# Scatters of slot rows in pairs that each wait for a score of attention, with new places for every piece of the attention stage

**Profile.** The page is one execution under the profiler, slowest core; times in us unless marked ns, Lnnn a source line. Parts: engine busy times, 40 slices in busy tenths (PEclk is TensorE's granted clock), DMA queues, the critical chain, the costliest instruction groups (busy, mean ns, idle before and its releaser), DMA issues. The chain is left out here.

```text
span 1086.1 us, 30251 instructions
## 1 busy us (share of the span) xinstructions
PE 854.8 (79%) x10693; PEld 589.8 (54%) x10693; DVE 868.4 (80%) x1919; ACT 630.5 (58%) x1303; POOL 545.1 (50%) x497
## 2 busy tenths in 40 slices
PE   0168999999998879979999999603999999999100
PEld 0025555556565446545556657402899999998100
DVE  3389999999989988999988896664877787777266
ACT  1067657657766637727666774232877877788100
POOL 1554434454412221167876667420688888878300
PEclk9979999999999989989999999955999999999655
DMA  2697785596554021207665354467889888873499
GB/s 63 173 240 183 201 198 145 149 240 165 130 139 99 2 59 33 67 21 211 186 187 158 113 171 139 130 224 177 169 189 196 174 199 180 190 169 104 144 413 375
DMA packets 250720, 176.64 MB, mean 163 GB/s; under 512 B 171609, under 2 KB 231487, under 8 KB 250576
## 3 DMA queue, kind: packets, MB, share of 16 engines
q1 hardware_dynamic: 234064, 128.28, 48.6%
q0 software_dynamic: 13056, 33.84, 9.4%
q10 hardware_dynamic: 3456, 12.58, 2.9%
HBM read 60.80 MB, written 80.25 MB: 130 GB/s over the span
## 5 line engine op out<-in xcount | busy, mean ns | idle before, releaser
L546 DVE SCALAR_TENSOR_TENSOR acc<-pre,taps,acc 128x512 f32<-128x512 f32 x288 | 234.5, 855 | 1.0
L1023 PE MATMUL bank<-xT,wh 128*128 128x512 f16 x512 | 158.7, 400 | 37.3 <-DMA xT<-xrows_hl 29.4
L1352 POOL DMA_INDIRECT y_tok<-ys,dest x144 | 146.6, 1018 | 40.0 <-issue 35.2
L981 POOL DMA_INDIRECT xsort<-xpair,slots x128 | 131.5, 1027 | 44.7 <-issue 44.1
L1415 ACT ACTIVATE gl<-tb,be,g 128x128 f32<-128x128 f32 x288 | 108.2, 456 | 48.9 <-PE tb L1391 48.8
L609 DVE TENSOR_TENSOR sc<-sbank,causal 128x512 f32<-128x512 f32 x128 | 87.7, 685 | 31.5 <-ACT sc L832 21.4
L1081 PE MATMUL sbank<-qt,km 32*128 32x128 f32 (+1 forms) x2048 | 87.9, 286 | 29.3 <-DVE sc L609 27.5
L832 ACT ACTIVATE sc<-sbank 128x256 f32<-128x256 f32 x128 | 48.9, 382 | 95.7 <-PE sbank L1081 94.1
L1023 PEld LDWEIGHTS bank<-xT,wh 128*128 128x128 f16 x512 | 45.4, 101 | 105.1 <-DMA xT<-xrows_hl 29.7
L1081 PEld LDWEIGHTS sbank<-qt,km 32*128 32x128 f32 x2048 | 70.3, 188 | 56.8 <-DVE sc L609 31.5
L1458 DVE BATCH_NORM_STATS2 st<-hb 128x6 f32<-128x256 f32 x144 | 54.9, 423 | 50.1 <-PE hb L1375 49.1
(11 more groups left out here) (208 smaller groups left out, 2197.1 us busy)
## 6 DMA issues: line engine op xcount, KB each, us to landing
xsort<-blank SPq DMA_DIRECT2D x16, 1170.0 KB, 9.0
xs<-in_x SPq DMA_DIRECT2D x16, 512.0 KB, 5.1
xrows_hl<-xhl SPq DMA_DIRECT2D x16, 512.0 KB, 8.7
xa<-in_x SPq DMA_DIRECT2D x16, 512.0 KB
attn_rows<-at SPq DMA_DIRECT2D x16, 512.0 KB
xpair<-xrows_hl SPq DMA_DIRECT2D x16, 512.0 KB, 5.0
stage<-in_w SPq DMA_DIRECT2D x16, 512.0 KB, 4.7
resident<-attn_rows SPq DMA_DIRECT2D x16, 512.0 KB
```

The costliest lines, as they stand in the source:

```text
L546: ins = v.scalar_tensor_tensor(out=y, in0=pre[:, blk, :, j:j + P], scalar=taps[:, blk, j:j + 1], in1=y, op0=ALU.mult, op1=ALU.add)
L981: pool.indirect_dma_start(out=xsort, out_offset=bass.IndirectOffsetOnAxis(ap=slots[:, s, g * B + b:g * B + b + 1], axis=0), in_=xpair[g % ...
L1023: last = mm(bank(name, i)[:], w[:, m, h, o * P:(o + 1) * P], x[:, part + h, :], start=n == 0, stop=n == 5)
L1352: pool.indirect_dma_start(out=y_tok, out_offset=bass.IndirectOffsetOnAxis(ap=dest[:, 2 * u + k:2 * u + k + 1], axis=0), in_=ys[u % 4][:, k ...
```

**Starting point.**

| what | before |
|---|---|
| time, median of 3 runs (lowest to highest) | 1086.64 us (1086.46 to 1086.92) |
| the profiled execution's own time, and its span | 1087.94 us, span 1086.1 us |
| busy, share of the span: TensorE, VectorE, ScalarE, GpSimd | 79%, 80%, 58%, 50% |
| issues of the scatter, GpSimd | 128, 131.5 us busy, 1027 ns mean |
| blank rows, SyncE's transfers | 16 of 1170 KB, 9.0 us from issue to landing |
| normalised rows, SyncE's transfers | 16 of 512 KB, 8.7 us from issue to landing |
| DMA queues, share of 16 engines: q1, q0 | 48.6%, 9.4% |

**Task.**

```python
x = L0_attn_hidden_states                       # (4, 2048, 256), f32
xn = _layernorm(x, axis=-1)
x = x + _L0_attn_ref(xn, ...) + _L0_ffn_ref(xn, ...)

# attention: q, k, v from projections, short_conv (4 taps), silu, l2norm of q and k
def step(W, chunk):
    inter = einsum('bqhk,bhkv->bqhv', q_c, W)
    intra = einsum('bhqk,bkhv->bqhv', einsum('bqhd,bkhd->bhqk', q_c, k_c) * mask, v_c)
    return W + einsum('bchk,bchv->bhkv', k_c, v_c), inter + intra
# then a layernorm per head, a gate (x @ Wg.T) and the projection Wo

# experts
probs = softmax(x_flat @ Wr + br)
topk_w, topk_idx = top_k(probs, 2); topk_w /= sum(topk_w)
h = gelu(_layernorm(x_flat @ W1[e] + b1[e]) * g1[e] + be1[e])
y = sum over the two experts e of topk_w * (h @ W2[e] + b2[e])
```

**Change tried.** The scatter of a chunk, before two pieces of four indirect transfers, becomes four pieces of two. Each piece has a further wait: piece k of chunk g waits for the score number 64 + 4g + k of attention, counted from the first of step 0 with 8 a step, so that the first piece waits for the first score of step 8, and the last for the last score of step 15. The strides of the four pieces are 6.5, as before. All places are new. Seen from an engine's own order, the larger moves are these: the blank rows stand, on SyncE, 80 places behind the loads of the same number and not 21; on VectorE the scan of the ranks stands ahead of the state update (`raw`) of step 9 and not behind it, and the scan, the base and the two slot pieces are spread over 23 places and not 8.

```diff
+PACE = 64
-STRIDE = {... 'pair': 6.5, 'tail': 6.5, 'scat0': 6.5, 'scat1': 6.5}
+STRIDE = {... 'pair': 6.5, 'tail': 6.5, 'scat0': 6.5, 'scat1': 6.5, 'scat2': 6.5, 'scat3': 6.5}
 PLACE = {
-    'pe': {'s0': -93.87, 'o0': -89.18, ... 'p0': -114.94, ... 'wo0': -54.8, 'wo1': -51.6, ...
-    'dve': {'m0': -85.38, ... 'raw': -82.33, ... 'r_max': 19.3, ... 'r_key1': 37.86, 'r_wts': 54.4, 'r_scan': 64.72, 'r_base': 66.49, 'r_slot0': 70.42, 'r_slot1': 72.98, ...
-    'act': {... 'at0': -41.4, 'at1': -37.59, ...
-    'pool': {'root': -73.47, 'normal': -66.98, 'low': -59.55, 'state': -18.57, 'res': 16.14, 'r_shift': 76.46, ... 'r_off0': 114.71, 'r_off1': 114.9, 'r_off2': 115.06, 'r_mine0': 121.81, 'r_mine1': 125.8, 'scat0': 127.0, 'scat1': 129.81},
-    'sp': {'load': -116.17, 'rows': -95.01, 'route': -93.89, 'att': -94.43, 'out': -17.52, 'blank': -95.42, 'xa': -26.81, 'pair': 82.63},
+    'pe': {'s0': -103.08, 'o0': -100.44, ... 'p0': -123.3, ... 'wo0': -67.27, 'wo1': -63.41, ...
+    'dve': {'m0': -95.02, ... 'raw': -94.23, ... 'r_max': 7.4, ... 'r_key1': 26.8, 'r_wts': 37.6, 'r_scan': 43.09, 'r_base': 44.03, 'r_slot0': 59.02, 'r_slot1': 66.22, ...
+    'act': {... 'at0': -53.51, 'at1': -51.99, ...
+    'pool': {'root': -78.75, 'normal': -71.34, 'low': -70.49, 'state': -27.35, 'res': 1.97, 'r_shift': 57.99, ... 'r_off0': 101.1, 'r_off1': 101.16, 'r_off2': 102.62, 'r_mine0': 104.01, 'r_mine1': 113.85, 'scat0': 111.59, 'scat1': 112.13, 'scat2': 119.83, 'scat3': 120.97},
+    'sp': {'load': -122.28, 'rows': -101.34, 'route': -93.82, 'att': -101.25, 'out': -29.13, 'blank': -42.24, 'xa': -37.8, 'pair': 75.64},
 }
...
-            def scatter(s):
+            def scatter(k):
+
+                s, part = divmod(k, 2)
+
                 def f(g):
                     if g == 0:
                         blanked.wait_all(pool, NCH)
                     pool.wait_ge(n_slot, s + 1)
                     pair_in.wait(pool, g)
                     s_tail.wait(pool, g, 1)
-                    for b in range(B):
+                    step, t = divmod(PACE + 4 * g + k, 8)
+                    s_s.wait(pool, step, t + 1)
+                    for b in (2 * part, 2 * part + 1):
                         pool.indirect_dma_start(out=xsort, ...).then_inc(scattered[g % 3], 16)
                 return f
...
-                pieces.update({f"r_rank{n}": route_ranked(n), f"r_mine{n}": route_mine(n), f"scat{n}": scatter(n)})
+                pieces.update({f"r_rank{n}": route_ranked(n), f"r_mine{n}": route_mine(n)})
+            pieces.update({f"scat{k}": scatter(k) for k in range(4)})
```

More of the change, by code:

```diff
@@ L41 @@
 ROW = 2 * D + 8
+PACE = 64
 MAGIC = 1597463007.0
 PLACES = 16
-STRIDE = {'load': 8, 'rows': 8, 'route': 8, 'stats': 8, 'moments': 8, 'bias': 8, 'logit': 8, 'high': 8, 'root': 8, 'normal': 8, 'low': 8, 'blank': 8, 'pair': 6.5, 'tail': 6.5, 'scat0': 6.5, 'scat1': 6.5}
+STRIDE = {'load': 8, 'rows': 8, 'route': 8, 'stats': 8, 'moments': 8, 'bias': 8, 'logit': 8, 'high': 8, 'root': 8, 'normal': 8, 'low': 8, 'blank': 8, 'pair': 6.5, 'tail': 6.5, 'scat0': 6.5, 'scat1': 6.5, 'scat2': 6.5, 'scat3': 6.5}
 COUNT = {'rank0': 1, 'rank1': 1, 'rank2': 1, 'rank3': 1, 'r_max': 1, 'r_inv': 1, 'r_top0': 1, 'r_key0': 1, 'r_rest': 1, 'r_top1': 1, 'r_key1': 1, 'r_wts': 1, 'r_scan': 1, 'r_base': 1, 'r_slot0': 1, 'r_slot1': 1, 'r_tile0': 1, 'r_tile1': 1, 'r_tile2': 1, 'r_exp': 1, 'r_shift': 1, 'r_prob': 1, 'r_rank0': 1, 'r_rank1': 1, 'r_fresh': 1, 'r_both': 1, 'r_off0': 1, 'r_off1': 1, 'r_off2': 1, 'r_mine0': 1, 'r_mine1': 1}
 PLACE = {
[3 rows of a table removed]
-    'pool': {'root': -73.47, 'normal': -66.98, 'low': -59.55, 'state': -18.57, 'res': 16.14, 'r_shift': 76.46, 'r_prob': 82.54, 'r_rank0': 82.86, 'r_rank1': 83.17, 'r_fresh': 90.55, 'r_both': 94.37, 'r_off0': 114.71, 'r_off1': 114.9, 'r_off2': 115.06, 'r_mine0': 121.81, 'r_mine1': 125.8, 'scat0': 127.0, 'scat1': 129.81},
-    'sp': {'load': -116.17, 'rows': -95.01, 'route': -93.89, 'att': -94.43, 'out': -17.52, 'blank': -95.42, 'xa': -26.81, 'pair': 82.63},
[4 rows of a table added]
+    'sp': {'load': -122.28, 'rows': -101.34, 'route': -93.82, 'att': -101.25, 'out': -29.13, 'blank': -42.24, 'xa': -37.8, 'pair': 75.64},
 }
```

**Predicted.** In attention no scatter was taken to set the pace, with TensorE full and VectorE nearly so in the scatter steps. From 1086.6 us, minus 2 (fill), minus 2 (routing), plus 1 (new order), it printed 1083.5 us, range 1076 to 1091.

**Effect.** The kernel now needs 1.7% more time.

The change makes the kernel slower. Over 8 runs of each, the changed kernel took 1105.9 us (1102.42 to 1109.21), the kernel before 1086.85 us (1084.72 to 1089.22): ratio 1.0171, 95% interval 1.0152 to 1.0191. The profiled execution took 1105.31 us, its span is 1103.5 us.

A forecast was written before the change was run, and what follows sets the result against it.

The forecast's parts named there:

- I give the pacing itself 0 us.: Attention steps with scatters: waiting for scores leaves the scatters' rate nearly unchanged and their end within a few microseconds; 0 us.
- 2 us of the fill: Start of the kernel: blank rows moved out of competition with loads, row stores and transposes; 2 us gained.
- 2 us back: Routing, at 345 and 460 us: scan and slots spread into stretches where VectorE has time free; 2 of 14 idle us gained.
- what some new order costs in the steps (+1): Attention steps: allowance for some new order of pieces costing time; 1 us lost.
- The strongest way to the other side: Last steps: GpSimd's state update and residual adds behind waiting scatters, blank rows delaying transposes mid-attention; near 1091 us, no separate chance.

**Why the prediction was wrong.**

The forecast was 1083.5 us, in a range from 1076 to 1091 us; the kernel took 1105.9 us, ratio 1.0171 to before.

**The main cause.** The change gives the pieces of every attention step a new repeating order on TensorE, VectorE, ScalarE and GpSimd. With that order alone (SyncE's transfers and the pieces of routing put back about where they were, the pacing left in) the kernel took 1.0248 times the time before (1.02 to 1.0295): it makes the whole loss by itself, some 27 us, and SyncE's new order gives some 7 us back. The loss shows as idle time of VectorE. In the same 411 us of attention VectorE works 370.3 us after and 385.7 us before, so 15.4 us more of it are waits; its waits for TensorE's products are 19.6 us against 4.9 us (129 to 540 us). That order alone can make such waits was shown on one engine: VectorE's new order alone in the kernel before, with TensorE's left as it was, gave 75.0 us of waits for TensorE in that window, and 1.0917 times the time. The Trainium skill's page "PSUM — Partial Sum Buffer", section "Engine vs sequencer instructions", says that the queues of ScalarE, VectorE and GpSimd are strict FIFO; the trace of that last kernel agrees, since VectorE stood up to 6.8 us ahead of its state update, waiting for one product, with everything behind it held.

**What stays open.** No single piece could be named. In the changed kernel the state update moved ahead on GpSimd (1.0163), the second half of the output projection moved back on TensorE (1.0234), the state update and the roots moved back on VectorE (1.0198), or spare products put in TensorE's 2 us wait (1.0147), each removed or shortened the wait that they were aimed at, and none brought the kernel near the time before. Which pairs of pieces must move together wasn't found. Nor was it settled which of the four engines' orders makes the loss, or by what link: TensorE, itself busy for over 90% of attention, had a granted clock of 0.93 against 0.97 in the 411 us, with 73.3 us of busy time for 1000 products where it had 70.0. Over the 5126 products, taken as the same mix, that is an estimated 17 us, as much as VectorE's extra idle time, so the lower clock may carry the loss as well as follow from it. No experiment kept the clock up under the new order.

**"I give the pacing itself 0 us."** Right. The pacing alone took 1087.42 us, ratio 0.9995 (0.9978 to 1.0012). It was read from the right rows: scatters already spread over 208 us, and GpSimd with time to spare.

**"2 us of the fill", from the blank rows moved out of the start.** Right in mechanism and sign, and too small. The first wait for transposed rows fell by 3.4 us (29.4 to 26.0), and with SyncE's old order put back into the changed kernel it was 29.1 us. That kernel took 1.0239 instead of 1.0171 times the time before, so SyncE's new order is worth some 7 us: in the profiles 5.2 us until step 0 and 3.8 us over steps 0 to 5. It was put back as a whole, so the share of the blank rows in it isn't shown. The blank rows didn't fall only where the DMA engines had rested, at a share of 0.11, but ran from 142.2 to 445.9 us.

**"2 us back" from the spread of routing.** Not seen. With routing's old places the changed kernel took 1.0158, with the new ones 1.0171, within the uncertainty of both, so a gain of 2 us was neither seen nor quite ruled out. That VectorE is full in one stretch and has 5 us of 40 free in another doesn't say that work moved there is free. The new places put four of GpSimd's five operations over whole tables on top of VectorE's short chain of step 8, and TensorE had a wait of 7.1 us there; with the old places it had it in step 9.

**"what some new order costs in the steps (+1)".** This is the step that failed: the term for the new repeating order was put at 1 us without a reason. The forecast looked at the pieces that the change was about, transfers, routing and scatters, and put a flat 1 us on the new places of everything else. The runs gave some 27 us for it (0.0248 of 1089 us); less SyncE's 7 us that is about the 19 us measured. (The sum itself comes to 1083.6, printed as 1083.5 us, which changes nothing.) The rows ahead of the forecast had the warning: VectorE busy 45.68 of 50 and 34.36 of 35 us, TensorE 40.00 of 40 us in the steps with scatters. Two engines that are both nearly full and hand results to each other eight times a step leave little free time to take up a product that comes 1 to 2 us after its reader stands in line, and such a slip can come back in every step. That is the likely way, not a shown one. An order of that kind can't be called neutral for want of a reason against it; the range should have reached well above 1091 us.

**The strongest way to the other side**, scatters with waits that hold up the state update and the residual add on GpSimd, at 1091 us, wasn't what happened: steps 10 to 15, which have the scatters, take 155.0 us against 153.0, and 152.4 with the pacing alone. GpSimd did stand still once, for 36.8 us until 491.0 us, with the state update behind it, but for slot numbers from VectorE and not for a score; with routing's old places no wait there was longer than 6.5 us, and the time hardly moved (1.0158 against 1.0171). Nor was it SyncE's order with the blank rows in the middle of attention: that order was a net gain.

**What to carry to other kernels.**

When a change renews a whole order of work, cost the repeated part first: find the engine with the least idle time in a step, and for each of its pieces compare where the producer's piece stood and now stands, because one late product can be paid in every step. That comparison would have marked VectorE's new order alone; no run tested how well it forecasts a size. In a loop where two engines are each over 90% busy, a new order alone can move the time by several per cent with no work added, so give it a term and a range of that size. And don't expect a wait's length back by taking it away: here a wait was filled or moved away in three kernels and shortened in a fourth, and none of them was measurably faster.

**What the runs showed of the hardware that was not expected.**

- Two convolution taps on VectorE took 4.05 us beside two of GpSimd's elementwise operations (2.36 and 1.18 us), where one takes 0.74 us nearby. A product of two 128x64 tiles took 1.20 us, and 0.22 us in step 0: it started inside GpSimd's operation of 2.14 us and ended about with it (299.8 and 299.7 us). The mask, which reads one of its two inputs from a bank of TensorE's, kept its 0.69 us (at 297.85 us) inside that same operation. The Trainium skill's page "SBUF — State Buffer", section "SBUF: two separate sides", calls the port pair of VectorE and GpSimd an exclusive lock, taken by a VectorE operation with two SBUF inputs against a GpSimd operation that reads SBUF; the trace agrees.
- The granted clock fell after waits of quite different lengths. In the kernel before it stays at 1.00 from 165 to 325 us with single waits of 1.01 to 1.29 us; with the filler products it fell to 0.76 in the 4 us from 240 us on, just behind a wait of 0.99 us. The length of one wait doesn't tell whether the clock falls.
- The stores of normalised rows (median of 16) land in 8.7 us with the blank rows beside all of them, in 4.1 us where the blank rows start only at 142.2 us, behind half of the stores, and in 9.3 us with SyncE's old order put back into the changed kernel.
